# A dynamic convolution with batch norm: another order for the first tile, one DMA per written half, and the last unit in quarters

**Profiler page.** The page is one execution under the profiler, slowest core; times in us unless marked ns, Lnnn a source line. Parts: engine busy times, 40 slices in busy tenths (PEclk is TensorE's granted clock), DMA queues, the critical chain, the costliest instruction groups (busy, mean ns, idle before and its releaser), DMA issues.

```text
span 4228.9 us, 46249 instructions
## 1 busy us (share of the span) xinstructions
PE 2874.5 (68%) x12320; PEld 2316.0 (55%) x12320; DVE 2386.3 (56%) x2232; ACT 2719.1 (64%) x1826; POOL 4.5 (0%) x14
## 2 busy tenths in 40 slices
PE   0999999999999999999999999999100000000000
PEld 0888888888888888888888888888000000000000
DVE  1787878888887888888788888878100000000000
ACT  8777777777777777777777776555444444444444
POOL 0000000000000000000000000000000000000000
PEclk9999999999999999999999999999555555555555
DMA  9988888898898888889888887666999999999998
GB/s 373 298 290 296 290 294 293 276 309 290 280 305 294 293 290 296 290 280 306 295 293 291 294 291 237 200 201 236 405 428 429 428 428 428 427 428 429 428 429 355
DMA packets 324470, 1376.61 MB, mean 326 GB/s; under 512 B 62032, under 2 KB 62288, under 8 KB 209744
## 3 DMA queue, kind: packets, MB, share of 16 engines
q1 hardware_dynamic: 262992, 839.31, 57.6%
q10 hardware_dynamic: 61440, 536.92, 31.7%
HBM read 838.06 MB, written 536.87 MB: 325 GB/s over the span
## 4 chain that ended last, share of the span: by engine, by line
PE 68%; DMA 14%; ACT 4%; issue 4%; ACTq 3%; another core or an unknown queue 3%; SPq 2%; DVE 0%; DVEq 0%
PE ps L751 68%; DMA out_dram<-arena 6%; DMA rest<-raw_conv 5%; ACT arena L499 4%; ACTq L483 3%; SPq L299 2%; DMA ahead<-raw_conv 2%; DMA arena<-in_x_dram 2%; DVE sample_mv L622 0%; DVE rest L589 0%; DVE w_sum L573 0%; ACT arena L371 0%; SPq L226 0%; PE ps L721 0%
## 5 line engine op out<-in xcount | busy, mean ns | idle before, releaser
L751 PE MATMUL ps<-head,w_head 128*128 128x512 f32 x4096 | 1121.4, 395 | 10.4 <-DVE head L596 10.1
L751 PE MATMUL ps<-rest,w_head 128*128 128x512 f32 x4096 | 1120.6, 395 | 0.0
L751 PE MATMUL ps<-head,w_rest 128*128 128x512 f32 x4096 | 1120.5, 395 | 0.0
L589 DVE TENSOR_TENSOR rest<-x_tile,head 128x2560 fp32r<-128x2560 f32 x256 | 723.5, 2826 | 459.0 <-ACT head L388 457.8
L413 ACT ACTIVATE arena<-ps 128x1024 f32<-128x1024 f32 x512 | 520.2, 1016 | 571.3 <-PE ps L751 571.3
L751 PEld LDWEIGHTS ps<-head,w_head 128*128 128x128 f32 x4096 | 770.2, 188 | 196.0 <-issue 13.2
L751 PEld LDWEIGHTS ps<-head,w_rest 128*128 128x128 f32 x4096 | 770.6, 188 | 184.3 <-DVE w_rest L582 0.2
L751 PEld LDWEIGHTS ps<-rest,w_head 128*128 128x128 f32 x4096 | 769.0, 188 | 187.0 <-DVE rest L603 4.2
L388 ACT ACTIVATE head<-x_tile 128x2560 fp32r<-128x2560 f32 x256 | 644.3, 2517 | 177.8 <-ACT arena L413 173.5
L608 DVE BATCH_NORM_STATS2 stats<-arena 128x512 f32 (+1 forms) x1024 | 633.0, 681 | 14.4 <-ACT arena L413 6.6
L407 ACT ACTIVATE head<-head 64x2072 fp32r<-64x2072 f32 x256 | 496.6, 1940 | 8.1
(11 more groups left out here) (66 smaller groups left out, 116.9 us busy)
## 6 DMA issues: line engine op xcount, KB each, us to landing
arena<-in_x_dram SPq DMA_DIRECT2D x256, 1024.0 KB, 7.6
raw_conv<-arena ACTq DMA_DIRECT2D x256, 1024.0 KB, 5.9
out_dram<-arena ACTq DMA_DIRECT2D x512, 512.0 KB, 9.0
x_tile<-in_x_dram SPq DMA_DIRECT2D x2040, 128.0 KB, 2.6
ahead<-raw_conv SPq DMA_DIRECT2D x128, 1024.0 KB, 43.2
head<-raw_conv SPq DMA_DIRECT2D x64, 1024.0 KB, 43.9
rest<-raw_conv SPq DMA_DIRECT2D x64, 1024.0 KB, 44.1
x_tile<-in_x_dram SPq DMA_DIRECT2D x512, 64.0 KB, 2.7
```

The costliest lines, as they stand in the source:

```text
L589: nc.vector.tensor_tensor(split_view(rest, slot), x_view(slot), split_view(head, slot).bitcast(F32), ALU.subtract).then_inc(rest_ready, 1)
L751: last = nc.tensor.matmul(ps[:, 4 * slot + bank, :], w[:, s, :], part[:, slot, 2 * bank:2 * bank + 2, at:at + X], start=(i == 0 and s == 0 ...
```

**Old kernel.**

| what | before |
|---|---|
| median of three executions | 4229.63 us |
| the profiled execution: time, span | 4230.76 us, 4228.9 us |
| TensorE (PE) busy, matmuls | 2874.5 us, 12320 |
| ScalarE (ACT) busy | 2719.1 us |
| VectorE (DVE) busy | 2386.3 us |
| HBM read, written | 838.06 MB, 536.87 MB |
| DMA share and rate, last stage (3600 to 4000 us) | 1.01, 428 GB/s |
| first matmul of the convolution | 100.82 us |
| last read of the raw result has landed | about 4209.7 us |

**Reference program.**

```python
B, CIN, COUT, H, W, K, KS = (8, 32, 32, 512, 512, 4, 3)
pooled = x.mean(axis=(2, 3))
att = softmax(pooled @ w_att.T + b_att, axis=1)
k_comb = einsum('bk,koiuv->boiuv', att, kernels)
out = conv(x[i], k_comb[i], padding='SAME')          # for each image i
mean = out.mean(axis=(0, 2, 3)); var = out.var(axis=(0, 2, 3))
out = (out - mean) * (gamma * rsqrt(var + EPS)) + beta
return maximum(out, 0.0)
```

**Change tried.** In the first stage the four small parameter loads move from SyncE's queue to ScalarE's; of the last channel's sum ScalarE takes one half and VectorE the other, and TensorE adds them with a second small matmul; the loads of the second tile wait for VectorE's half sum. Twelve matmuls whose result is not used are put ahead of the first tile. In the first tile the order of the copies on ScalarE and VectorE is changed, and TensorE makes the first product for all four banks, then the second, then the third. In the last stage a written half (2 MB) is one DMA instead of four of 512 KB. The last unit is read in two halves with a signal each, and normalised and written in four quarters.

```diff
@@ SyncE
-            sp.dma_start(watt[:, :, :], w_att.partition_broadcast(P)).then_inc(params_loaded, 16)
...
+                if fixed(n) and n == 1:
+                    sp.wait_ge(last_summed, 1)
...
+            def read_last():
+                src = raws[1][B // 2 - 1, P - QUAD * G:P, 0:TILES * STRETCH]
+                src = src.rearrange("(c q) (t h x) -> c h t q x", c=QUAD, t=TILES, h=HALVES)
+                for half in range(HALVES):
+                    signal = last_half_loaded if half else read_loaded[RING_IN - 1]
+                    for c in range(QUAD):
+                        dst = read_tile[RING_IN - 1][c:P:QUAD, :].rearrange("p (q h x) -> p h q x", q=G, h=HALVES)
+                        sp.dma_start(dst[:, half, :, :], src[c, half, :, :, :]).then_inc(signal, 16)
@@ ScalarE
+            act.dma_start(watt[:, :, :], w_att.partition_broadcast(P)).then_inc(params_loaded, 16)
...
+            nc.scalar.activation(arena[:, 3, 0:FLAT // 2], arena[:, 3, 0:FLAT // 2], ACT.Copy,
+                                 accum_out=sums[:, CI - 1:CI]).then_inc(pool_summed, 1)
             exponentials(0)
             act.wait_ge(zeros_set, 2)
             split_head(0, 0, 0)
+            copy_head(0, 0)
             split_w_head(0)
-            copy_head(0, 0)
...
-                for c in range(QUAD):
-                    act.dma_start(dst[half, c, :, :], flat_tile[c:P:QUAD, half, :]).then_inc(out_written[half], 16)
+                act.dma_start(dst[half, :, :, :], flat_tile[:, half, :]).then_inc(out_written[half], 16)
...
+            def last_unit():
+                done = 2 * HALVES * (B * UNITS - 1)
+                act.wait_ge(read_loaded[RING_IN - 1], 16 * QUAD * B * UNITS // RING_IN)
...
+                for half in range(HALVES):
+                    if half == 1:
+                        act.wait_ge(last_half_loaded, 16 * QUAD)
+                    act.wait_ge(out_written[half], 16 * (B * UNITS - 1))
+                    for k in range(2):
+                        for f in range(2):
+                            nc.scalar.activation(norm_tile[:, half, f, :, 2 * k:2 * k + 2, :],
+                                                 source[:, half, f, :, 2 * k:2 * k + 2, :], ACT.Relu,
+                                                 bias=unit_shift[:, UNITS - 1:UNITS],
+                                                 scale=unit_scale[:, UNITS - 1:UNITS]).then_inc(normalised, 1)
+                        act.wait_ge(normalised, done + 4 * half + 2 * k + 2)
+                        act.dma_start(dst[half, k, :, :, :],
+                                      flat_tile[:, half, k * FLAT:(k + 1) * FLAT]).then_inc(out_written[half], 16)
@@ VectorE
+            dve.wait_ge(first_loaded[3], 4 * CI)
+            nc.vector.tensor_reduce(last_sum[:, :], arena[:, 3, FLAT // 2:FLAT], AX_X, ALU.add).then_inc(last_summed, 1)
             dve.wait_ge(params_loaded, 16 * 4)
             attention(0)
             combine(0)
+            dve.wait_ge(head_ready, 1)
+            to, of = upper_of_odd(head, 0)
+            nc.vector.tensor_copy(to, of).then_inc(odd_head_up_ready, 1)
+            split_w_rest(0)
             split_rest(0, 0)
-            split_w_rest(0)
-            copy_odd(0, 0)
+            dve.wait_ge(rest_ready, 1)
+            for to, of in (lower_of_odd(rest, 0), upper_of_odd(rest, 0)):
+                nc.vector.tensor_copy(to, of).then_inc(odd_rest_ready, 1)
@@ TensorE
+                first = fixed(b) and b == 0
+                last = nc.tensor.matmul(ps[:, 3, 0:CI], ones[:, :], sums[:, :], start=True, stop=not first)
+                if first:
+                    pe.wait_ge(last_summed, 1)
+                    last = nc.tensor.matmul(ps[:, 3, CI - 1:CI], ones[:, :], last_sum[:, :], start=False, stop=True)
...
+            for _ in range(WARM):
+                nc.tensor.matmul(ps[:, 7, 0:P], ones[:, :], ident[:, :], start=True, stop=True)
+
+            def first_tile():
+                pe.wait_ge(w_head_ready, 1)
+                pe.wait_ge(odd_head_low_ready, 1)
+                pe.wait_ge(odd_head_up_ready, 1)
+                for i, (w, part) in enumerate(((w_head, head), (w_rest, head), (w_head, rest))):
+                    if i == 1:
+                        pe.wait_ge(w_rest_ready, 1)
+                    if i == 2:
+                        pe.wait_ge(odd_rest_ready, 2)
+                    for bank in range(4):
+                        for s in range(TAPS):
+                            at = (ODD - 1, 0, ODD, 1)[s]
+                            last = nc.tensor.matmul(ps[:, bank, :], w[:, s, :], part[:, 0, 2 * bank:2 * bank + 2, at:at + X],
+                                                    start=(i == 0 and s == 0), stop=(i == 2 and s == TAPS - 1))
+                        if i == 2 and bank % 2:
+                            last.then_inc(pair_done, 1)
```

More of the change, by code:

```diff
@@ L64, in dynamic_conv_batchnorm_relu @@
     HALVES = 2
+    WARM = 12
     assert TILES % 2 == 0 and CI == TILES
@@ L112, in dynamic_conv_batchnorm_relu @@
         sums = sb("sums", [P, CI])
+        last_sum = sb("last_sum", [P, 1])
         pooled = sb("pooled", [P, CI])
@@ L145, in dynamic_conv_batchnorm_relu @@
         pool_summed = sem("pool_summed")
+        last_summed = sem("last_summed")
+        last_half_loaded = sem("last_half_loaded")
         zeros_set = sem("zeros_set")
@@ L229, in _ @@
                 load_channel(0, c, c, first_loaded[c])
-            sp.dma_start(watt[:, :, :], w_att.partition_broadcast(P)).then_inc(params_loaded, 16)
-            sp.dma_start(batt[:, :], b_att.partition_broadcast(P)).then_inc(params_loaded, 16)
-            sp.dma_start(gam[:, :], gamma.partition_broadcast(P)).then_inc(params_loaded, 16)
-            sp.dma_start(bet[:, :], beta.partition_broadcast(P)).then_inc(params_loaded, 16)
             def load_x(b, t, slot):
@@ L310, in _, with ring @@
                 sp.wait_ge(raw_written[s], 16 * B * TILES // 2)
-            def ring(b, v, next_b, next_v, i):
+            def read_last():
[6 more added lines that the diff above has]
+                        sp.dma_start(dst[:, half, :, :], src[c, half, :, :, :]).then_inc(signal, 16)
+            def ring(b, v, next_b, next_v, i, last=False):
                 for s in range(RING_IN):
@@ L318, in ring @@
                     sp.wait_ge(normalised, 2 * HALVES * u + 2 * HALVES)
-                    read(next_b, RING_IN * next_v + s, s, i)
+                    if last and s == RING_IN - 1:
+                        read_last()
+                    else:
+                        read(next_b, RING_IN * next_v + s, s, i)
             for i in range(2):
@@ L325, in _ @@
                 b = (i + 1) * B // 2 - 1
-                ring(b, 0, b, 1, i)
+                ring(b, 0, b, 1, i, last=i == 1)
                 if i == 0:
@@ L329, in _ @@
             for s in range(RING_OUT):
-                sp.wait_ge(out_written[s], 16 * QUAD * B * UNITS)
+                sp.wait_ge(out_written[s], 16 * B * UNITS + 16)
         @block.gpsimd
@@ L422, in write_raw @@
                 act.dma_start(dst, raw_tile[:, slot, :, :].rearrange("p w x -> p (w x)")).then_inc(raw_written[slot], 16)
-            with act.Fori(0, CI // 4) as u:
+            act.dma_start(watt[:, :, :], w_att.partition_broadcast(P)).then_inc(params_loaded, 16)
+            act.dma_start(batt[:, :], b_att.partition_broadcast(P)).then_inc(params_loaded, 16)
+            act.dma_start(gam[:, :], gamma.partition_broadcast(P)).then_inc(params_loaded, 16)
+            act.dma_start(bet[:, :], beta.partition_broadcast(P)).then_inc(params_loaded, 16)
+            with act.Fori(0, CI // 4 - 1) as u:
                 for s in range(4):
@@ L428, in _ @@
                     sum_channel(4 * u + s, s)
+            for s in range(4):
+                act.wait_ge(first_loaded[s], 4 * CI)
+                if s < 3:
+                    sum_channel(CI - 4 + s, s)
+            nc.scalar.activation(arena[:, 3, 0:FLAT // 2], arena[:, 3, 0:FLAT // 2], ACT.Copy,
+                                 accum_out=sums[:, CI - 1:CI]).then_inc(pool_summed, 1)
             exponentials(0)
@@ L480, in write, with normalise @@
                 dst = out[bass.ds(b, 1), bass.ds(QUAD * u, QUAD), :, :]
-                dst = dst.rearrange("b c (t h r) x -> h (b c) t (r x)", t=TILES, h=HALVES)
-                for c in range(QUAD):
-                    act.dma_start(dst[half, c, :, :], flat_tile[c:P:QUAD, half, :]).then_inc(out_written[half], 16)
-            def normalise(b, v, first=False):
-                for s in range(RING_IN):
+                dst = dst.rearrange("b c (t h r) x -> h t (b c) (r x)", t=TILES, h=HALVES)
+                act.dma_start(dst[half, :, :, :], flat_tile[:, half, :]).then_inc(out_written[half], 16)
+            def last_unit():
+                done = 2 * HALVES * (B * UNITS - 1)
+                act.wait_ge(read_loaded[RING_IN - 1], 16 * QUAD * B * UNITS // RING_IN)
```

(25 more changed lines are left out.)

**Effect.** About level: a run takes 0.37% less time than it did.

The changed kernel takes 4213.37 us (median of seven executions, 4212.43 to 4219.23) against 4229.63 us before: a ratio of 0.9963, 95% interval 0.9954 to 0.9973. The profiled execution took 4216.23 us, 2.9 us above the median; its span is 4214.4 us, 14.5 us less than the 4228.9 us of before.

The account below looks back on a forecast made before the run. Bounds: image 0's loads until 88 us, TensorE from 101 to 2976 us, then the DMA engines. Start 6 us, last stage 2 us and end 8 us sum to 16 us, giving 4213 us, range 4204 to 4223.

Parts of the forecast that it names:

- The forecast sum: Whole kernel: start 6 us, larger DMAs 2 us and end 8 us, together 16 us or 0.4%, giving 4213 us.
- start 6 us: First stage up to the first tile: copy order, halved sum, early matmuls and closed load dip together save 6 us.
- end 8 us: After the last read: 19.1 us shrink to about 10; the first half's write delays that read some 1.5 us; 8 us left.
- 2 us for the larger DMAs: Last stage: engines full at 428 GB/s and bytes unchanged, so fewer, larger DMAs give next to nothing, 2 us.
- fewer completions: Last stage: the reason given for the 2 us expected from fewer, larger DMAs.
- The order of the copies: Start: ScalarE's odd-row copy before w_head, VectorE's right behind w_sum; first matmul moves from 100.82 to about 97.8, 3 us.
- Halving the last channel's sum: Start: halving the last channel's sum gives 0.9 us, before the added matmul's cost.
- the added matmul: Start: costs 0.3 us, taken off the 0.9 us from halving the last channel's sum.
- The loads: Loads of image 0: without the parameters the dip to 0.87 may close, worth 2 us, of which 1.4 counted.
- the twelve early matmuls: Before the first tile: they should spare some of the first matmuls' slowness, 1 us of at most 2.
- The way to slower: Last stage: single 2 MB writes take 1.5% off the rate for 1250 us, costing 19 us: 4233 or 4240 us.

**Why the forecast time held, though its terms did not.**

The main cause of the measured outcome is the single DMA for each written half. With it alone the kernel took 4219.09 us against 4230.74 us, 11.6 us less, where the whole change gave 16.3 us (4229.63 to 4213.37). The start alone gave 3.0 us at the median and the last unit's split alone 2.5 us, neither of them clear of noise by the times; by these medians the three add up to 17.1 us.

**The forecast sum, 4213 us.** It was met to 0.4 us, but because two terms that were too high (start 6 us, end 8 us) made up for one that was far too low (2 us for the larger DMAs). In the traces the three gave 1.8, 2.6 and 10.0 us. That the time agreed was luck, and is no proof of the reasoning.

**The step that failed: full DMA engines make fewer, larger DMAs worth next to nothing, 2 us.** That they are full is so: share 1.01 and 428 GB/s in mid-stage, before and after. But 16 engines full on the mean can be full unequally. Before, the work of about one engine was left at the end: the share was 0.07 and then 0.05 while the last read was awaited until 4209.7 us, and in the last 63.9 us the engines lost 17.3 us. The lag is no matter of the end alone. A unit's read is done when its signal has all of its increments, sixteen from each DMA, which fits one from each engine. Before, the last sixteenth came 1.9 us behind the others on the mean of the first 16 units, then 7.7, 12.5 and 15.4 us in the next three sixteens.

With one DMA for each written half and nothing else changed the lag was 9.7 us in the last 16 units, and the engines lost 7.0 us at the end, so that 10.3 of the 11.5 us by which that kernel's last stage was shorter are idle time that went. The count of DMAs matters by itself: with each unit's read in one DMA as well, and ScalarE's issuing unchanged, the lag was 2.7 us and the last unit began another 4.5 us earlier; the kernel before with each read in 16 DMAs had a lag of 26.1 us and took 4261.08 us. From 192 to 384 and from 384 to 768 DMAs the last unit began later by 23.5 ns for each DMA (4.51 us/192, 9.04 us/384); from 768 to 1536 by 39.9 ns, because there the rate sank as well. In the step from 384 to 768 ScalarE's issuing differs too; that the cost for each DMA is the one of the other step, where it does not, speaks against a large share for it, but no run holds the count and changes the issuing alone.

The forecast's reason, fewer completions, is not where the gain lies. Between 3100 and 4000 us there are 4418 packets under 512 B after the change (8802 before), sixteen for each DMA, of 9 ns each by the packet records, so over 16 engines the difference is 2.5 us at most; and the bytes moved in that stretch are 385.37 MB after and 385.30 MB before, worth 0.2 us. The Trainium skill says in "DMA: Bandwidth & Descriptors", section "Anatomy of one DMA — SWDGE (gpsimd) path", of DMAs that GpSimd issues, that on trn2 the write of the semaphore is essentially free; the trace, in which SyncE and ScalarE issue them, agrees, with 9 ns. Why one engine lags, and why more with more DMAs, no run here shows. The same page, section "Latency and other measured facts", says that two of the 16 engines are usually slower than the others in traces, with a best guess at the cause that holds for DMAs issued by GpSimd alone; this trace has one engine's work left, does not number it, and has no DMA of GpSimd's.

**The end, 8 us: from the last read 19.1 us of normalising, issuing and landing, cut to about 10.** Too large (and its own terms leave 7.6, rounded up). From the last unit's first half to the end the kernel went from 19.14 to 16.50 us, and one DMA for each written half alone, with its issue of 0.55 us instead of 3.1, already made it 16.66. Splitting the last unit into halves and quarters assumes that its read ends last. In the changed kernel it waited for a write instead (5.79 us of idle, released by the output's landing), and the split took only 1.2 us more off the last stage (1232.7 us with the single DMAs alone, 1231.5 with the whole change). Alone, with four DMAs for each half in the other units, the split gave 6.0 us in its trace, 2.5 at the median.

**The start, 6 us.** The order of the copies gave what was forecast: from w_sum's end to the first matmul 1.70 us instead of 4.75, so 3.05 us for the forecast 3. Halving the last channel's sum gave 0.86 us, and the added matmul cost 0.38, as forecast (0.9 and 0.3). The loads missed: the dip closed (1.01 for 0.87), but in the profiled execution the later rate was 407 GB/s and the last channel landed 1.85 us late instead of 1.4 us early. That rate does not come from the new start, since the kernel with only the last unit's split changed, so with the old start, had 404, and the one with the new start alone 421. With the parameter loads put back into SyncE's queue the rate was 421 and the last channel landed 0.65 us later than with the start alone, so by these two traces the move itself is worth about that. And the twelve early matmuls missed: 1 us was forecast. The first 16 matmuls took 5.38 us where 16 at full clock take 3.74, 1.6 us lost where before 12 lost 2.1; in the kernel with the start alone 2.7 us were lost, with the parameter loads put back 1.4. TensorE's granted clock (its share of 2.4 GHz) was 1.00 when it restarted after an idle gap of 1.95 us, and fell to 0.50 about 1 us later; with the start alone it fell within a gap of 3.21 us. The Trainium skill says in "TensorE: Matmul & The Clock Gate", Part 1, that the half clock is the default and that work releases it; the trace agrees in the second, with 0.50 from 101 to 103 us while TensorE worked, and 1.00 from 104 us on.

**The way to slower: larger writes change how reads and writes share the engines, and the rate falls.** It did not fall, 428 GB/s before and after. The sharing did change, to the better: the last unit's waits passed from the read to the write, and the engines stayed full longer.

**What to carry to other kernels.**

A DMA share of 1.0 says that the engines are full on the mean, not that they finish together: look at the last tens of microseconds of a DMA-bound stage for a share near 1/16, and count what the others lose there. Where the DMAs' number can be cut at the same packet size, try it alone before splitting the last piece finer; here it gave 11.6 us at the median, and the split alone 2.5. Early matmuls with a gap of 2 to 3 us behind them gave back at most 0.7 us of 2.1 here; whether they pay without a gap no run tried. A forecast that fits in the sum should still be taken apart by terms.

**What the runs showed of the hardware that was not expected.**

- About one DMA engine's work was left over at the end of a 1244 us stage that was full throughout: share 0.05 to 0.07, 23 to 27 GB/s. The last sixteenth of the read signals fell behind steadily, from 1.9 us in the first quarter of the stage to 15.4 us in the last, and less with fewer DMAs.
- Between 192 and 768 DMAs in the last stage its way to the last unit grew by 23.5 ns for each; with 1536 the rate in mid-stage sank from 428 to 408 GB/s although the share stayed at 1.00 and the packets kept their size; an 8 KB read packet then took 327 ns on the mean, not 310.
- The first stage's loads ran at 421 or 422 GB/s in some executions and at 404 or 407 in others, whichever start the kernel had; with the same start the last channel then landed 2.5 to 4.7 us later.
- TensorE's granted clock went from 1.00 back to 0.50 about 1 us after a gap of 1.95 us between matmuls.
